# A 2-D Fourier convolution moved onto tiles of the TensorE array

## The diff under test

The first transform now reads two halves of `v_in`, four channels on partitions 0 to 55 and four on 64 to 119, and writes the real part to partitions 0 to 55 and the imaginary part to 64 to 119 of `ps_x`: 16 matmuls of 56x56 weights and 57 columns, on the four quadrants of the array, in place of 4 of 96x120 weights and 114 columns. The third transform writes real and imaginary part to the two partition halves of `ps_q`: 32 matmuls of 112x57 weights and 56 columns in place of 8 of 112x114 and 112. The fourth does four channels on each half of the columns: 2 matmuls of 224 columns, none of them accumulated onto another, where two were accumulated with half of each matrix zero. The second transform is the same. `ps_x` has two banks of PSUM. ScalarE copies `ps_x` in one operation instead of four, and takes the copy of `ps_y` over from VectorE. `back_h` runs one image later, and `image_h` ahead of `image_w`. `conv_in` in DRAM has rows of 56 columns instead of 64, and each load of `v_in` is two transfers. The loops take one chunk per turn instead of two. The clears of the padded buffers are gone; VectorE clears three PSUM tiles at the start instead.

```diff
-    t.V = dram("conv_in", (BATCH, SIDE, EXP, PADW))
+    t.V = dram("conv_in", (BATCH, SIDE, EXP, SIDE))
...
-        @block.gpsimd
-        def _(pool):
-            for n in range(2):
-                pool.memset(v_sb[n][:], 0.0).then_inc(v_cleared, 1)
...
-                        act.activation(v_sb[n][:, h, :, 0:SIDE], ps_v[h][:, 0:COLS].rearrange("p (r w) -> p r w", w=SIDE), ACT.Silu,
+                        act.activation(v_sb[n][:, h].rearrange("p r w -> p (r w)"), ps_v[h][:, 0:COLS], ACT.Silu,
                                        bias=k.bias[:, 2 + h:3 + h]).then_inc(v_ready, 1)
...
-        v_in = [sb(f"v_in{n}", [HK, CC * PADW]) for n in range(2)]
-        x_half = [sb(f"x_half{n}", [120, CC // 2, 2, NF]) for n in range(2)]
+        v_in = [sb(f"v_in{n}", [64 + SIDE, HC * SIDE]) for n in range(2)]
+        x_half = [sb(f"x_half{n}", [64 + SIDE, 2, HC * NF]) for n in range(2)]
         terms = sb("terms", [NFFT, 4, PC])
         prod = [sb(f"prod{n}", [NFFT, 2, PC]) for n in range(2)]
-        q_half = sb("q_half", [2 * NF, CC // 2, 2, SIDE])
-        y_sb = [sb(f"y_sb{n}", [2 * SIDE, CC // 2, SIDE]) for n in range(2)]
-        ps_x, ps_q, ps_y = psum("ps_x"), psum("ps_q"), psum("ps_y")
+        q_half = sb("q_half", [64 + NF, CC, SIDE])
+        y_sb = [sb(f"y_sb{n}", [64 + SIDE, HC, SIDE]) for n in range(2)]
+        ps_x, ps_q, ps_y = psum("ps_x", (128, 2, 512)), psum("ps_q"), psum("ps_y")
...
         def chunks(eng, body):
 
-            with eng.Fori(0, NCC // 2 - 1) as i:
-                for a in range(2):
-                    body(i * 2 + a, a)
-            for a in range(2):
-                body(NCC - 2 + a, a)
+            body(0)
+            with eng.Fori(1, NCC - 1) as c:
+                body(c)
+            body(NCC - 1)
 
         def inside(c, b=0):
 
             return not isinstance(c, int) or c * BATCH + b < NCC * BATCH
+
+        def before(c, b):
+            return (c, b - 1) if b else (c - 1, BATCH - 1)
 
         @block.sync
         def _(sp):
-            sp.wait_ge(cleared, 2)
-
-            def body(c, a):
+            def body(c):
                 for b in range(BATCH):
 
                     sp.wait_ge(x_ps, c * BATCH + b + 1)
-                    sp.dma_start(v_in[b % 2][0:SIDE, :], t.V[b, :, bass.ds(c * CC, CC), :].rearrange("h c w -> h (c w)")).then_inc(v_loaded[b % 2], 16)
+                    for r in range(2):
+                        src = t.V[b, :, bass.ds(c * CC + r * HC, HC), :].rearrange("h c w -> h (c w)")
+                        sp.dma_start(v_in[b % 2][64 * r:64 * r + SIDE, :], src).then_inc(v_loaded[b % 2], 16)
             chunks(sp, body)
...
-        @block.gpsimd
-        def _(pool):
-            for n in range(2):
-                pool.memset(v_in[n][:], 0.0).then_inc(cleared, 1)
-            for n in range(2):
-                pool.memset(x_half[n][:], 0.0).then_inc(cleared, 1)
 
         @block.tensor
         def _(pe):
             pe.sem_inc(x_ps, 2)
+            pe.wait_ge(cleared, 3)
 
             def image_h(n, b):
-                pe.wait_ge(v_loaded[b % 2], (n - b) * 8 + (b // 2 + 1) * 16)
+                pe.wait_ge(v_loaded[b % 2], (n - b) * 16 + (b // 2 + 1) * 32)
                 pe.wait_ge(x_half_r, n + 1)
-                for c in range(CC // 2):
-                    last = pe.matmul(ps_x[0:120, c * 2 * NF:(c + 1) * 2 * NF], v_in[b % 2][:, c * 2 * PADW:c * 2 * PADW + 120], k.fwd_h[:],
-                                     start=True, stop=True)
+                pe.sem_inc(x_seen, 1)
+                for c in range(HC):
+                    for r in range(2):
+                        rows = slice(64 * r, 64 * r + SIDE)
+                        for ri in range(2):
+                            last = pe.matmul(ps_x[64 * ri:64 * ri + SIDE, r, c * NF:(c + 1) * NF], v_in[b % 2][rows, c * SIDE:(c + 1) * SIDE],
+                                             k.fwd_h[rows, ri * NF:(ri + 1) * NF], start=True, stop=True)
                 last.then_inc(x_ps, 1)
 
             def image_w(n, b):
                 pe.wait_ge(x_half_r, n + 2)
                 pe.wait_ge(terms_r, n + 1)
                 for x in range(2):
-                    last = pe.matmul(ps_z[b % 2][x][0:NFFT, 0:PC], k.fwd_w[:, x, :], x_half[b % 2][:].rearrange("p c a f -> p (c a f)"), start=True, stop=True)
+                    last = pe.matmul(ps_z[b % 2][x][0:NFFT, 0:PC], k.fwd_w[:, x, :], x_half[b % 2][:].rearrange("p r x -> p (r x)"), start=True, stop=True)
                 last.then_inc(z_ps, 1)
 
             def back_w(n, b):
                 pe.wait_ge(prod_r, n * 2 + 4)
-                for c in range(CC // 2):
+                pe.wait_ge(q_r, n + 1)
+                for c in range(CC):
                     for x in range(2):
-                        last = pe.matmul(ps_q[0:2 * NF, c * NFFT:(c + 1) * NFFT], prod[b % 2][:, x, c * 2 * NF:(c + 1) * 2 * NF],
-                                         k.inv_w[:, x, :], start=(x == 0), stop=(x == 1))
+                        for ri in range(2):
+                            last = pe.matmul(ps_q[64 * ri:64 * ri + NF, c * SIDE:(c + 1) * SIDE], prod[b % 2][:, x, c * NF:(c + 1) * NF],
+                                             k.inv_w[:, x, ri * SIDE:(ri + 1) * SIDE], start=(x == 0), stop=(x == 1))
                 last.then_inc(q_ps, 1)
 
             def back_h(n):
-                pe.wait_ge(q_r, n + 1)
+                pe.wait_ge(q_r, n + 2)
                 pe.wait_ge(y_r, n + 1)
-                for x in range(2):
-                    last = pe.matmul(ps_y[0:2 * SIDE, 0:CC // 2 * SIDE], k.inv_h[:, x, :], q_half[:, :, x, :],
-                                     start=(x == 0), stop=(x == 1))
+                for a in range(2):
+                    last = pe.matmul(ps_y[64 * a:64 * a + SIDE, 0:HC * SIDE], k.inv_h[:], q_half[:, a * HC:(a + 1) * HC, :].rearrange("p c w -> p (c w)"),
+                                     start=True, stop=True)
                 last.then_inc(y_ps, 1)
...
-            def body(c, a):
+            def body(c):
                 for b in range(BATCH):
                     n = c * BATCH + b
                     back_w(n, b)
+                    if b or not isinstance(c, int) or c:
+                        back_h(n - 1)
+                    if inside(c, b + 3):
+                        image_h(n + 3, (b + 3) % BATCH)
                     if inside(c, b + 2):
                         image_w(n + 2, b + 2)
-                    back_h(n)
-                    if inside(c, b + 3):
-                        image_h(n + 3, b + 3)
             chunks(pe, body)
+            back_h(NCC * BATCH - 1)
...
             def copy_x(n, b):
                 act.wait_ge(x_ps, n + 3)
-                for a, lo in ((0, 0), (1, 64)):
-                    for x, to in ((0, 0), (1, 64)):
-                        src = ps_x[lo:lo + SIDE, 0:PC].rearrange("p (c x f) -> p c x f", x=2, f=NF)[:, :, x]
-                        last = act.activation(x_half[b % 2][to:to + SIDE, :, a], src, ACT.Copy)
-                last.then_inc(x_half_r, 1)
+                act.activation(x_half[b % 2][:], ps_x[0:64 + SIDE, :, 0:HC * NF], ACT.Copy).then_inc(x_half_r, 1)
+
+            def copy_q(n):
+                act.wait_ge(q_ps, n + 1)
+                act.wait_ge(y_ps, n)
+                act.activation(q_half[:].rearrange("p c w -> p (c w)"), ps_q[0:64 + NF, 0:CC * SIDE], ACT.Copy).then_inc(q_r, 1)
+
+            def copy_y(c, b):
+                act.wait_ge(y_ps, c * BATCH + b + 1)
+
+                act.wait_ge(y_stored[b % 2], c * (BATCH * 16) + (b // 2 + 1) * 32)
+                act.activation(y_sb[b % 2][:].rearrange("p c w -> p (c w)"), ps_y[0:64 + SIDE, 0:HC * SIDE], ACT.Copy).then_inc(y_r, 1)
 
             def store(c, b):
                 act.wait_ge(y_r, c * BATCH + b + 2)
-                dst = t.Y[b, bass.ds(c * CC, CC), :].rearrange("(c a) (h w) -> a h c w", a=2, w=SIDE)
-                for x in range(2):
-                    act.dma_start(dst[x], y_sb[b % 2][x * SIDE:(x + 1) * SIDE]).then_inc(y_stored[b % 2], 16)
-            act.wait_ge(cleared, 4)
+                for a in range(2):
+                    dst = t.Y[b, bass.ds(c * CC + a * HC, HC), :].rearrange("c (h w) -> h c w", w=SIDE)
+                    act.dma_start(dst, y_sb[b % 2][64 * a:64 * a + SIDE]).then_inc(y_stored[b % 2], 16)
+            act.wait_ge(cleared, 3)
             for b in range(3):
                 copy_x(b, b)
 
-            def body(c, a):
+            def body(c):
                 for b in range(BATCH):
                     n = c * BATCH + b
-                    act.wait_ge(q_ps, n + 1)
-                    act.activation(q_half[:].rearrange("p c r w -> p (c r w)"), ps_q[0:2 * NF, 0:CC // 2 * NFFT], ACT.Copy).then_inc(q_r, 1)
+                    last = b or not isinstance(c, int) or c
+                    copy_q(n) if last else first_q()
+                    if last:
+                        copy_y(*before(c, b))
```

(60 more changed lines are left out.)

## What the kernel has to compute

```python
def tno2d(v, g):
    a = jnp.zeros((NUM_HEADS, 2 * N, 2 * M, HEAD_DIM), dtype=g.dtype)
    a = a.at[:, _RI[:, None], _CI[None, :], :].set(g)
    vf = jnp.fft.rfft2(v, s=(2 * N, 2 * M), axes=(2, 3))
    af = jnp.fft.rfft2(a, axes=(1, 2))
    y = jnp.fft.irfft2(vf * af[None], s=(2 * N, 2 * M), axes=(2, 3))
    return y[:, :, :N, :M, :]
...
u = jax.nn.silu(xn @ W_u.T + b_u)
v = jax.nn.silu(xn @ W_v.T + b_v)
...
y = tno2d(v, g)
out = u * y
return out @ W_o.T + b_o + shortcut
...
x = x + _L0_conv_ref(_gn(x), ..., 56, 56)
x = x + _L1_conv_ref(_gn(x), ...)
```

## The kernel as it stood

| | |
|---|---|
| median of 3 runs | 3455.01 us (3449.85 to 3470.73) |
| profiled execution, its own time | 3453.9 us |
| span of the profile | 3452.1 us |
| TensorE busy | 3105.7 us (90%) |
| weight loads busy | 2447.4 us (71%) |
| VectorE busy | 2082.8 us (60%) |
| ScalarE busy | 1465.4 us (42%) |
| of the convolution, 690 to 1840 us: TensorE busy | 1149.00 of 1150 us, granted clock 1.00 |
| same stretch: VectorE, ScalarE, DMA share | 866.71 us, 459.47 us, 0.19 |
| attention, 2200 to 3450 us: TensorE busy | 1103.07 of 1250 us, granted clock 0.98 |
| input stage, 0 to 345 us: TensorE busy, DMA share | 233.59 us, 0.73 |

### One profiled run, no edit

How to read it: one execution, slowest core, us unless ns; L and a number is a source line. 1 busy time by engine, 2 the same in 40 slices (tenths; PEclk the granted TensorE clock), 3 DMA queues, 4 the chain that set the end, 5 groups by cost and what they waited for, 6 DMA issues and landing times. The chain is left out here.

```text
span 3452.1 us, 106112 instructions
## 1 busy us (share of the span) xinstructions
PE 3105.7 (90%) x44337; PEld 2447.4 (71%) x44337; DVE 2082.8 (60%) x3843; ACT 1465.4 (42%) x3353; POOL 276.3 (8%) x169
## 2 busy tenths in 40 slices
PE   5686989999999999999999897788988988989887
PEld 4463379777777777777778443577877777777777
DVE  4452532677777777777777575555555555555553
ACT  3464442434343434343343343454544444444441
POOL 0000020000000000000000023111111111111111
PEclk7787889999999999999999998899999999999999
DMA  6876000011111111111111795655655565555552
GB/s 141 244 229 198 1 1 1 21 43 45 42 45 42 44 44 42 44 43 45 42 45 43 305 392 236 107 82 89 109 85 104 88 105 106 92 102 93 100 84 53
DMA packets 997859, 326.10 MB, mean 94 GB/s; under 512 B 859612, under 2 KB 969867, under 8 KB 992395
## 3 DMA queue, kind: packets, MB, share of 16 engines
q1 hardware_dynamic: 674706, 173.46, 24.3%
q10 hardware_dynamic: 322809, 147.46, 15.4%
HBM read 161.40 MB, written 159.42 MB: 93 GB/s over the span
## 5 line engine op out<-in xcount | busy, mean ns | idle before, releaser
L783 ACT ACTIVATE x_half<-ps_x 56x228 f32<-56x228 f32 x1024 | 366.4, 358 | 705.2 <-PE ps_x L729 696.3
L819 DVE TENSOR_TENSOR terms<-spec,ps_z 112x456 f32<-112x456 f32 x1024 | 572.5, 620 | 17.1 <-PE ps_z L737 12.6
L737 PE MATMUL ps_z<-x_half,fwd_w 120*112 120x456 f32 x1024 | 457.9, 570 | 1.0
L744 PE MATMUL ps_q<-inv_w,prod 112*114 112x112 f32 x4096 | 451.1, 263 | 1.5 <-DVE prod L824 1.5
L744 PEld LDWEIGHTS ps_q<-inv_w,prod 112*114 112x114 f32 x4096 | 430.1, 180 | 2.6 <-DVE prod L824 2.6
L1159 PE MATMUL ps_l<-q_mixed,k_blocks 32*64 32x64 f32 x12544 | 232.1, 221 | 74.5 <-issue 72.6
L830 DVE COPY y_sb<-ps_y 112x224 f32<-112x224 f32 x256 | 100.2, 392 | 298.4 <-PE ps_y L752 298.4
L1110 POOL TENSOR_TENSOR k_blocks<-k_mixed,same_of 128x896 f32<-128x896 f32 x112 | 193.3, 1726 | 1068.9 <-ACT k_mixed L1253 1068.9
L1159 PEld LDWEIGHTS ps_l<-q_mixed,k_blocks 32*64 32x64 f32 x12544 | 207.1, 134 | 91.3 <-issue 81.7
L729 PEld LDWEIGHTS ps_x<-fwd_h,v_in 96*120 96x120 f32 x2048 | 257.5, 186 | 13.0 <-DMA v_in<-conv_in 5.4
L729 PE MATMUL ps_x<-fwd_h,v_in 96*120 96x114 f32 x2048 | 257.7, 269 | 6.7 <-DMA v_in<-conv_in 5.0
(11 more groups left out here) (139 smaller groups left out, 4450.5 us busy)
## 6 DMA issues: line engine op xcount, KB each, us to landing
conv_in<-v_sb ACTq DMA_DIRECT2D x112, 256.0 KB, 3.3
v_in<-conv_in SPq DMA_DIRECT2D x256, 112.0 KB
qk_heads<-st_qk ACTq DMA_DIRECT2D x56, 476.0 KB, 4.6
qk_rows<-qk_heads SPq DMA_DIRECT2D x56, 476.0 KB, 6.7
conv_out<-y_sb ACTq DMA_DIRECT2D x512, 49.0 KB
y<-conv_out SPq DMA_DIRECT2D x8, 1792.0 KB, 13.2
x_in<-in_x SPq DMA_DIRECT2D x8, 1568.0 KB, 9.6
shortcut<-short ACTq DMA_DIRECT2D x8, 1568.0 KB, 6.2
```

What stands on the lines that cost most here:

```text
L737: last = pe.matmul(ps_z[b % 2][x][0:NFFT, 0:PC], k.fwd_w[:, x, :], x_half[b % 2][:].rearrange("p c a f -> p (c a f)"), start=True, stop=True)
L744: last = pe.matmul(ps_q[0:2 * NF, c * NFFT:(c + 1) * NFFT], prod[b % 2][:, x, c * 2 * NF:(c + 1) * 2 * NF], k.inv_w[:, x, :], start=(x == ...
L783: last = act.activation(x_half[b % 2][to:to + SIDE, :, a], src, ACT.Copy)
L819: last = dve.tensor_tensor(terms[:, x, :], k.spec[0:NFFT, s, bass.ds(c * CC, CC), :].rearrange("p c f -> p (c f)"), ps_z[b % 2][z][0:NFFT, ...
```

## Forecast, written ahead of the run

TensorE was taken to bound the convolution. Transforms of 0.6, 1.9 to 2.1, 0.4 and 1.62 us gave an image of 4.5 to 4.7 us instead of 4.94, a gain of 65 to 105 us: 3365 us, range 3315 to 3435.

## On the chip

Run time went down by 3.2%.

The kernel after takes 3348.03 us (median of 4 runs, 3334.73 to 3353.43) against 3452.43 us before (4 runs, 3448.70 to 3470.73): a ratio of 0.968, 95% interval 0.964 to 0.972. The profiled execution has a span of 3332.9 us.

A forecast was written before the change was run, and what follows sets the result against it.

The forecast's parts named there:

- TensorE, busy for 1149 of 1150 us: Convolution, 690 to 1840 us: TensorE bounds the kernel, at the full granted clock; one image takes 4.94 us, 256 times.
- six copies per image: ScalarE in the convolution: copies in three operations instead of six, and should not bound an image of 4.5 us.
- The first transform on four quadrants: L729: 32 records of 57 columns on four tiles at 17 to 19 ns each, about 0.6 us instead of 0.84.
- The fear that the quadrants overlap only in pairs: First transform at 1.05 us; with 36 ns back records, image 5.37 us, 3565 us; slower by over 1% had 0.08.
- The last transform on two column halves: L752, the second back transform: half the column passes, 0.4 us instead of 0.76.
- The first back transform: L744: from 16 records to 64 of 56 columns, 30 to 33 ns each, 1.9 to 2.1 us against 1.72, a loss.
- The fear of 36 ns: Weight loads hold the 64 back records at 36 ns (2.3 us); part of the 3565 us case; slower by over 1% 0.08.
- keeps its size: L737, the width transform: stays at 1.62 us for 4 records, 0.89 ns per column and record.
- VectorE and ScalarE bound nothing: Convolution: VectorE needs 3.5 us per image and loses its copy, ScalarE copies less; neither should bound 4.5 us.
- the unpadded input stage moved nothing: Input stage: narrower stores save bytes but no packets; nothing was counted for them.

## Review

### Why the time came out as predicted, and which steps were wrong

**The outcome.** I forecast 3365 us (3315 to 3435), and the kernel took 3348.03 us against 3452.43. The forecast put the whole gain down to array tiles. In fact the image went from 4.94 to 4.48 us by three things. 0.21 us (54 us in all) is a wait of TensorE for ScalarE's copies of `ps_x` that is gone. 0.10 us is what the tiles bring net in the old order of the steps (4.72 us with the wait taken out, 4.63 us on the tiles). 0.15 us is what the new order adds on the tiles, as it has three changes of tile shape (whole array, column halves, quadrants) per image and not four (4.63 to 4.48 us).

**What took the wait away.** Either of two parts of the change is enough for it. The new schedule alone, on the old matmuls with their four copies, brought the image to 4.73 us. The single copy alone is enough on the tiles: with the order of before and one copy of `ps_x` in place of four, the copy ended 1.13 us before the width transform loaded its weights. So the 54 us are not the schedule's alone. The single copy was not tried without the tiles, whose layout it needs.

**The step that failed: TensorE, busy for 1149 of 1150 us, was taken to bound the stage, and no wait was counted.** It did wait. In the kernel before, ScalarE's four copies of `ps_x`, 1.43 us together, ended just as the width transform wanted them, so TensorE stood 0.12 us after the first back transform and then had 0.09 us of weight load in the open. The profile counts no idle time for it, because the record of the last matmul runs on for about 0.16 us after the next could start. With two of the four copies left out and the order as before, the kernel took 3401.94 us against 3458.61, and the image 4.72 us. With the new schedule alone and no tiles it took 3398.35 us against 3459.11, and 4.73 us. The sign in the profile was there: the copy ended at 1202.80 us, the weight load started at 1202.85, and the load did not go ahead of its matmul. I had also given ScalarE six copies per image before; it ran five, and VectorE the sixth.

**The first transform on four quadrants: right.** 0.6 us was forecast, 0.57 measured, from 0.84. With the same matmuls issued quadrant by quadrant it took 1.32 us and the kernel 3544.69 us, so overlap makes it. The fear that the quadrants overlap only in pairs (1.05 us) did not come true.

**The last transform on two column halves: right in kind.** 0.4 us was forecast, 0.48 measured, from 0.76. With that step alone put back on the whole array the kernel took 3497.62 us, more than before the change.

**The first back transform: forecast too dear.** I took 30 to 33 ns per record and a loss of 0.2 to 0.4 us. It measured 1.72 us for 64 records, 27 ns each. The rate came from dividing busy time by records, and busy time holds the last record's tail once per group. Start to start, the same kind of matmul in the attention of the kernel before comes out lower:

```profile
3292.27 1.85 PE L1136 MATMUL ps_s<-v_blocks 128*64 128x64 f32 x56
3293.95 1.80 PE L1170 MATMUL ps_o<-p_norm,v_blocks 128*64 128x64 f32 x56
```

That is 1.68 us for 56 records, 30 ns each. Scaled from 64 to 56 columns it gives an estimate of about 26 ns, near the 27 measured. The fear of 36 ns, with weight loads as the limit, did not come true either. Against its undisturbed 1.60 us the step did lose 0.12 us.

**The width transform: "keeps its size" was wrong by 0.09 us, or by 0.18 against its undisturbed 1.53.** It is a whole-array step between tiled ones, and a change of tile shape cost TensorE 0.1 to 0.2 us here. The next weights are not loaded ahead over it: their load starts with the matmul (both at 1204.60 us for the width transform after). How much of the cost is that load and how much the end of the matmuls in flight was not tried apart. With one more change of shape per image and nothing else the kernel took 3380.03 us and the image 4.62 us instead of 4.48. The Trainium skill, TensorEngine Tiling (Array Packing), section Key Properties, says that changing the tiling mode drains TensorE; the traces agree, with 0.14 us for the added change here.

**Why the sum held, and where it was luck.** 4.5 to 4.7 us per image was forecast, 4.62 us by the middle of the terms, and 4.48 came out. The first back transform was 0.28 us under its term (1.72 for 1.9 to 2.1), the width transform 0.09 us and the last one 0.08 us over theirs, the first 0.03 us under. That the changes of shape, which I had not counted, were outweighed by a rate read too high is luck. In the kernel after VectorE and ScalarE bound nothing, and the unpadded input stage moved nothing (the convolution starts at 645.64 us instead of 645.47), both as forecast.

**What the turn of the loop can cost.** With the old schedule on the new tiles the kernel took 3462.32 us, as much as before the change. Of that, some 85 us were eleven stands at turns of the loop: TensorE was idle for 5 us with its inputs there, each time with 9 more packets of the instruction queue; in the 5 to 7 us behind each the granted clock was 0.50 to 0.69. With the same sequence turned behind the long matmuls of the width transform the stands were gone and the kernel took 3373.91 us. Long matmuls ahead of the turn are no guard by themselves: with the new schedule and only the records of the first back transform in another order, TensorE stood 3.1 to 3.3 us at 4 of 30 turns, right behind those long matmuls. The forecast had no term for the turn; the kernel after has no such stand.

### What to carry to other kernels

Don't read "no wait" from a busy share near 100%: records of matmuls overlap by their tails, so look for a weight load that starts with its matmul instead of ahead of it where the tile shape stays the same, and for a copy that ends just before. When small matmuls move onto tiles, put steps of one tile shape side by side and count the changes of shape per round, which cost 0.1 to 0.2 us each here. When a new layout merges copies, ask whether the merged copy, and not the new order, took a wait away. Take the cost of a small matmul from start to start of whole groups, not from busy time over count. Look at the turns of the loop for stands and extra packets of the instruction queue after every reordering; moving the turn to another place of the same sequence was worth 88 us in one kernel here.

### What the runs showed of the hardware that I had not expected

- A change of tile shape costs 0.14 us per image when one is added (4.48 to 4.62 us). A whole-array step between column halves and quadrants took 0.94 us where one between whole-array steps took 0.76 (with slightly smaller weights), and it lengthened the step ahead of it by 0.11 us.
- Records on one quadrant followed each other every 41 ns (1.32 us for 32 records of 57 columns), below the 48 ns that 57 columns would take at the whole array's measured 0.84 ns each (1.53 us for 4 records of 456 columns). No run says why; the changes from one quadrant to the next can overlap, but there are only three.
- TensorE can stand at the turn of a loop while packets of the instruction queue arrive. With the old schedule on the tiles there were eleven stands and 99 more packets than in the kernel after, 1.62 MB more, 16 KB each. The Trainium skill, Runtime: NRT & Kernel Launch, section Instruction fetch mechanics, has instruction memory refilled in 16 KiB blocks, and a taken branch to a target outside the window wait for its page; the packet size agrees. But only 11 of the 30 turns stood. None did when the same sequence turned behind long matmuls, and 4 of 30 did, for 3.1 to 3.3 us and with 36 more packets, when the first back transform was issued half by half and the turn lay behind long matmuls too. What decides it was not found.
- Behind a stand of 5 us the granted clock was 0.54 over the next 7 us, where it had been 1.00 ahead of it, and it was 0.50 to 0.69 behind all eleven; the records of the first back transform then spanned 3.35 us instead of 1.89. In the kernel with the first back transform issued half by half it was 0.51 over the 6 us behind a stand of 3.1 us.
